# Seven layer-norm roots per sequence: their first guess from ScalarE's exp(-ln/2) instead of VectorE's bit trick, with one Newton step, and new places in the issue order

### Which function is being tuned?

```python
def _layer_norm(x, gamma, beta):
    mu = jnp.mean(x, axis=-1, keepdims=True)
    var = jnp.mean(jnp.square(x - mu), axis=-1, keepdims=True)
    return (x - mu) * jax.lax.rsqrt(var + LN_EPS) * gamma + beta
...
h = _L0_tok_ref(x, ...)                                   # one norm inside
h = h + _L0_attn_ref(_layernorm(h, axis=-1), ...)         # norm, norm of the norm, norm of y
h = h + _L0_ffn_ref(_layernorm(h, axis=-1), ...)          # product keys, top 16, gathered keys and values
h = h + _L1_attn_ref(_layernorm(h, axis=-1), ...)
h = h + _L1_ffn_ref(_layernorm(h, axis=-1), ...)
```

### What does the change do?

The inverse root's guess is now made by two ScalarE instructions, ln(variance + epsilon) and exp(-0.5 x), and VectorE does one Newton step where it did three after an integer guess. Each root signals its variance to ScalarE and waits for the guess; a new `yield` parts the two halves on VectorE. The tables of ScalarE are now loaded by hand: one set that holds exponential and logarithm, and one for Gelu. The mixer and the after part have scratch tiles of their own for the norms. The exponential of the selected scores is written in place. All ticks are new; those of TensorE's parts are shown, cut.

```diff
-    "PE mixer": (7.81, 14.8, 14.8, 25.12, 28.81, 34.84, 40.83, 43.84, 53.62, 68.84, 108.46, 110,),
-    "PE dense": (5.79, 12.76, 12.76, 12.76, 17.23, 17.23, 17.23, 18.05, 22.16, 22.98, 22.98, 22.98, 24.39, 25.91,
-        25.91, 25.91, 25.91, 25.91, 31.54, 34.02, 34.02, 36, 36, 36, 40.23, 40.23, 42.65, 42.77, 44.58, 49.62, 52.16,
-        59.47, 59.47, 66.41, 67.89, 69.21, 72.14, 84.08, 84.54, 86.37, 86.37, 95.66, 102.86, 102.86, 102.86, 105.66,
-        105.66, 107.82, 107.82, 107.82, 109.85, 109.85, 109.85, 110, 110, 110, 110, 110, 110, 110, 110, 110, 110,
...
+    "PE mixer": (10.23, 10.23, 17.32, 22.11, 33.79, 35.58, 40.63, 42.84, 65.81, 77.78, 86.89, 109.08,),
+    "PE dense": (4.51, 15.35, 16.09, 17.86, 17.86, 17.86, 17.86, 17.86, 20.15, 20.15, 27.78, 27.99, 31.85, 32.16,
+        32.16, 32.16, 32.5, 33.3, 33.3, 33.3, 33.82, 34.08, 35.7, 36.27, 38.75, 38.88, 38.88, 39.08, 40.94, 48.38,
+        50.7, 58.69, 67.07, 67.07, 67.07, 73.4, 82.48, 86.24, 88.61, 91.8, 103.66, 106.64, 109.05, 109.05, 109.97,
+        109.97, 109.97, 109.97, 109.97, 109.97, 109.97, 110, 110, 110, 110, 110, 110, 110, 110, 110, 110, 110, 110,
+        110, 110, 110, 110,),
...
-    "PE after": (0, 6.88, 10.88, 15.72, 15.72, 20.3, 23.29, 28.45, 35.21, 35.21, 39.68, 40.87, 46.47, 52.15, 68.05,
-        70.54, 70.63, 83.4, 94.63,),
...
+    "PE after": (0, 4.56, 13.76, 16.99, 19.33, 21.9, 30.78, 33.1, 34.06, 34.71, 39.27, 42.79, 45.7, 66.92, 72.73,
+        78.1, 80.61, 87.93, 89.1,),
...
-ROOT_GUESS = float(0x5F3759DF)
-NEWTON_STEPS = 3
+EXP_AND_LN, GELU = "natural_log_exp_and_others", "gelu_and_others"
+MIXER_ROOTS, AFTER_ROOTS = 5, 2
...
+        expo = shifted
...
                 weave(*parts)
+                at_end()
...
+            tables = [None]
+
+            def use(name):
+
+                if tables[0] != name:
+                    nc.scalar.preload_act_table_set(name)
+                    tables[0] = name
+
+            def root_guess(part, n, which, variance):
+
+                w = norms[part]
+                count = value(act, (n - 1) * (MIXER_ROOTS if part == "mixer" else AFTER_ROOTS) + which + 1)
+                act.wait_ge(params_landed, 16)
+                act.wait_ge(var_ready[part], count)
+                use(EXP_AND_LN)
+                nc.scalar.activation(w["log"][:, :], variance, ACT.Ln, bias=eps_col[:, :])
+                act.drain()
+                nc.scalar.activation(w["guess"][:, :], w["log"][:, :], ACT.Exp, scale=-0.5).then_inc(guess_ready[part], 1)
+
+            use(EXP_AND_LN)
             act.wait_ge(params_landed, 16)
             nc.scalar.activation(neg_a[:, :], par("a_log"), ACT.Exp).then_inc(a_ready, 1)
...
+                use(GELU)
                 nc.scalar.activation(igh_t[:, :], A[:, 256:384], ACT.Gelu, bias=par("b_ig"))
...
+                use(GELU)
                 nc.scalar.activation(fused[:, :], B[:, 0:D], ACT.Gelu).then_inc(fused_taken, 1)
+                for which, variance in enumerate((norms["mixer"]["mv"][:, 1:2], norms["mixer"]["mv"][:, 1:2], var_n[:, :])):
+                    yield
+                    root_guess("mixer", n, which, variance)
...
+                use(GELU)
...
+                use(EXP_AND_LN)
...
+                use(EXP_AND_LN)
...
+                for which in (3, 4):
+                    yield
+                    root_guess("mixer", n, which, norms["mixer"]["mv"][:, 1:2])
...
+                root_guess("after", n, 0, norms["after"]["mv"][:, 1:2])
+                yield
...
+                root_guess("after", n, 1, norms["after"]["mv"][:, 1:2])
+                yield
...
+                    use(EXP_AND_LN)
...
+            each_sequence(act, "ACT", mixer, select, dense, sums, after, lambda: use(EXP_AND_LN))
...
-            def root_of(raw):
-
-                V.tensor_scalar(var[:, :], raw, EPS, None, ALU.add)
-                V.tensor_scalar(minus_half[:, :], raw, EPS, -0.5, ALU.add, ALU.mult)
-                done()
-                V.tensor_scalar(rstd[:, :].bitcast(I32), var[:, :].bitcast(I32), -0.5, ROOT_GUESS, ALU.mult, ALU.add)
-                done()
-                for _ in range(NEWTON_STEPS):
-                    V.scalar_tensor_tensor(newton[:, :], rstd[:, :], minus_half[:, :], rstd[:, :], ALU.mult, ALU.mult)
-                    done()
-                    V.scalar_tensor_tensor(rstd[:, :], newton[:, :], 1.5, rstd[:, :], ALU.add, ALU.mult)
-                    done()
-
-            def normalize(o, x, signal):
-
-                V.bn_stats(stats[:, :], x)
-                done()
-                V.bn_aggr(mv[:, :], stats[:, :])
-                done()
-                root_of(mv[:, 1:2])
-                ins = V.tensor_scalar(o, x, mv[:, 0:1], rstd[:, :], ALU.subtract, ALU.mult)
+            def root_of(part, n, which, raw):
+
+                w = norms[part]
+                V.tensor_scalar(w["minus_half"][:, :], raw, EPS, -0.5, ALU.add, ALU.mult)
+                yield
+                count = value(dve, (n - 1) * (MIXER_ROOTS if part == "mixer" else AFTER_ROOTS) + which + 1)
+                dve.wait_ge(params_landed, 16)
+                dve.wait_ge(guess_ready[part], count)
+                done()
+                V.scalar_tensor_tensor(w["newton"][:, :], w["guess"][:, :], w["minus_half"][:, :], w["guess"][:, :],
+                                       ALU.mult, ALU.mult)
+                done()
+                V.scalar_tensor_tensor(w["rstd"][:, :], w["newton"][:, :], 1.5, w["guess"][:, :], ALU.add, ALU.mult)
+                done()
+
+            def normalize(part, n, which, o, x, signal):
+                w = norms[part]
+                V.bn_stats(w["stats"][:, :], x)
+                done()
+                V.bn_aggr(w["mv"][:, :], w["stats"][:, :]).then_inc(var_ready[part], 1)
+                done()
+                yield from root_of(part, n, which, w["mv"][:, 1:2])
+                ins = V.tensor_scalar(o, x, w["mv"][:, 0:1], w["rstd"][:, :], ALU.subtract, ALU.mult)
                 if signal is not None:
                     ins.then_inc(signal, 1)
...
                 yield
-                normalize(src[:, :], h0[:, :], None)
-                V.scalar_tensor_tensor(var_n[:, :], rstd[:, :], mv[:, 1:2], rstd[:, :], ALU.mult, ALU.mult)
-                done()
-                yield
-
-                root_of(var_n[:, :])
-                V.tensor_scalar(xn[:, :], src[:, :], rstd[:, :], None, ALU.mult).then_inc(xn_ready, 1)
+                yield from normalize("mixer", n, 1, src[:, :], h0[:, :], None)
+                w = norms["mixer"]
+                V.scalar_tensor_tensor(var_n[:, :], w["rstd"][:, :], w["mv"][:, 1:2], w["rstd"][:, :], ALU.mult,
+                                       ALU.mult).then_inc(var_ready["mixer"], 1)
+                done()
+                yield
+
+                yield from root_of("mixer", n, 2, var_n[:, :])
+                V.tensor_scalar(xn[:, :], src[:, :], w["rstd"][:, :], None, ALU.mult).then_inc(xn_ready, 1)
                 V.tensor_tensor(h0s[:, :], h0[:, :], src[:, :], ALU.add)
```

More of the change, by code:

```diff
@@ L45 @@
     "SP after": (82,),
[L46 to L52, removed]
@@ L53 @@
-    "ACT after": (5.6, 8.28, 15.67, 17.49, 26.45, 28.32, 31.11, 39.98, 39.98, 48.74, 55.61, 55.61, 56.78, 58.3,
[9 rows of a table removed]
[L63 to L69, removed]
@@ L70 @@
-    "DVE after": (4.63, 14.43, 16.54, 21.2, 24.42, 24.42, 36.62, 45.68, 48.87, 50.16, 52.5, 61.07, 61.94, 76.4,
-        95.33,),
+    "ACT mixer": (2.64, 17.75, 18.31, 19.4, 19.83, 21.62, 29.43, 30.49, 34.96, 40.91, 49.28, 63.82,),
+    "ACT select": (0, 47.51,),
+    "ACT dense": (1.01, 13.31, 14.4, 18.62, 19.44, 20.42, 24.35, 25.55, 28.02, 28.02, 28.02, 28.02, 30.4, 36.4,
+        38.88, 45.63, 49.87, 53.29, 56.93, 59.9, 76.95, 83.05, 83.55, 90.81, 98.56, 105.85, 105.85, 109.87, 110, 110,
+        110, 110, 110, 110,),
@@ new lines @@
+    "ACT sums": (10.79, 17.78, 17.78, 19.68, 25.54, 25.54, 27.12, 33.32, 37.8, 46.69, 49.22, 57.12, 66.04, 70.96,
+        79.05, 81.67, 88.53, 97.29, 97.29, 103.1,),
+    "ACT after": (12.95, 12.95, 15.89, 18.3, 24.64, 27.75, 28.63, 30.38, 38.9, 43.44, 48.35, 56.39, 59.58, 63.31,
[9 rows of a table added]
+    "DVE mixer": (14.38, 20.08, 20.08, 21.84, 21.84, 21.84, 21.98, 25.58, 29.73, 37.3, 40.2, 40.2, 43.23, 43.23,
+        46.12, 56.95, 56.95, 57.11, 60.25, 78.57,),
+    "DVE select": (0, 7.46, 8.61, 25.59, 33.78, 34.67, 34.67, 39.42, 41.13, 55.86, 59.81, 74.66, 74.66, 85.05, 90.18,
+        90.18, 96.9, 99.83,),
@@ L72 @@
+    "DVE dense": (3.64, 106.91,),
+    "DVE sums": (31.04, 36.56, 36.72, 45.99, 56.48, 64.75, 85.56, 85.56, 87.75, 87.75, 102.33, 102.33, 102.97,
+        102.97, 103.55, 103.55,),
+    "DVE after": (5.63, 11.57, 17.51, 23.44, 28.62, 30.48, 31.22, 34.76, 40.38, 40.38, 56.08, 56.45, 56.45, 63.43,
+        72.03, 74.71, 80.77,),
 }
@@ L178, in build_program @@
         tok_mask = sb("tok_mask", [T, 1])
[L179 to L182, removed]
```

(26 more changed lines are left out.)

### Where does the old version spend its time?

The page is one execution under the profiler, slowest core; times in us unless marked ns, Lnnn a source line. Parts: engine busy times, 40 slices in busy tenths (PEclk is TensorE's granted clock), DMA queues, the critical chain, the costliest instruction groups (busy, mean ns, idle before and its releaser), DMA issues.

```text
span 13826.1 us, 293376 instructions
## 1 busy us (share of the span) xinstructions
PE 12313.9 (89%) x72741; PEld 9076.1 (66%) x74018; DVE 11098.9 (80%) x54041; ACT 9505.2 (69%) x23680; POOL 8715.6 (63%) x8324
## 2 busy tenths in 40 slices
PE   5899988988899989998999899989998899889998
PEld 3666666666666666666666666666666666666666
DVE  6888888888888888888888887888788888888885
ACT  4666667666676667666667666767676676667766
POOL 4666666666666666666666666666666666666664
PEclk9888888898888888888888888888888888888888
DMA  2121122222212222112212221212122211212121
GB/s 63 43 43 42 41 43 42 42 40 42 43 42 40 42 43 43 40 42 43 43 40 42 42 43 41 41 43 42 41 41 42 43 42 41 42 43 43 40 42 34
DMA packets 293017, 583.42 MB, mean 42 GB/s; under 512 B 151616, under 2 KB 153792, under 8 KB 291008
## 3 DMA queue, kind: packets, MB, share of 16 engines
q0 software_dynamic: 268288, 547.36, 19.1%
q1 hardware_dynamic: 22976, 15.96, 0.4%
HBM read 558.59 MB, written 4.19 MB: 41 GB/s over the span
## 4 chain that ended last, share of the span: by engine, by line
PE 72%; DVE 16%; issue 5%; ACT 5%; DVEq 2%; DMA 0%; POOL 0%; ACTq 0%; another core or an unknown queue 0%; SPq 0%; POOLq 0%
PE bank L1038 26%; PE bank L1003 18%; PE bank L1008 6%; PE bank L996 6%; PE bank L901 3%; DVE top_i L1124 2%; DVE picked L1122 2%; DVE top_s L1118 2%; PE bank L857 2%; ACT kv L747 2%; DVEq L1054 1%; DVE top_s L1128 1%; PE bank L978 1%; PE bank L977 1%; DVE nmax L1399 1%
## 5 line engine op out<-in xcount | busy, mean ns | idle before, releaser
L542 POOL DMA_INDIRECT kv<-memory_table,rows x8192 | 8591.4, 1049 | 4889.3 <-DVE rows L1288 2431.1
L1038 PEld LDWEIGHTS bank<-table,wgt 128*128 128x128 f32 x32768 | 4504.6, 204 | 496.4 <-issue 68.7
L1038 PE MATMUL bank<-table,wgt 128*128 128x128 f32 x32768 | 4679.1, 289 | 6.6
L727 ACT ACTIVATE wgt<-bank 128x512 f32<-128x512 f32 x4096 | 2434.1, 594 | 2332.7 <-PE bank L1008 2329.7
L714 ACT ACTIVATE short<-bank,short_col 128x512 bf16<-128x512 f32 x4096 | 2793.1, 682 | 440.4 <-remote 440.4
L747 ACT ACTIVATE kv<-kv,weight 128x128 f32<-128x128 f32 x8192 | 2560.0, 394 | 0.0
L1003 PE MATMUL bank<-s_mid,sel 128*128 128x512 bf16 x4096 | 1664.8, 406 | 109.7 <-ACT wgt L727 41.7
L1003 PE MATMUL bank<-s_lo,sel 128*128 128x512 bf16 x4096 | 1656.3, 404 | 0.0
L1008 PE MATMUL bank<-short,push_down 128*128 128x512 bf16 x4096 | 1648.6, 402 | 0.3 <-ACT short L714 0.3
L996 PE MATMUL bank<-stair,sel 128*128 128x512 bf16 x3843 | 1553.1, 404 | 0.0
L1003 PE MATMUL bank<-s_hi,sel 128*128 128x512 bf16 x3072 | 1239.7, 404 | 264.7 <-DVE s_lo L1362 167.5
(11 more groups left out here) (277 smaller groups left out, 18817.7 us busy)
## 6 DMA issues: line engine op xcount, KB each, us to landing
kv<-memory_table,rows POOLq DMA_INDIRECT x8192
out<-h SPq DMA_DIRECT2D x128, 32.0 KB, 1.4
feat<-feature_table,feat_idx POOLq DMA_INDIRECT x128, 3.3
params_sb<-params SPq DMA_DIRECT2D x1, 1944.5 KB, 10.1
kv<-params SPq DMA_DIRECT2D x1, 1280.0 KB, 5.9
sim<-tokens SPq DMA_DIRECT2D x1, 64.0 KB, 9.7
table<-memory_table SPq DMA_DIRECT2D x1, 0.5 KB, 31.5
```

The costliest lines, as they stand in the source:

```text
L542: pool.indirect_dma_start(kv[:, h, t, :], None, memory_table, bass.IndirectOffsetOnAxis(rows[k][:, h, t:t + 1], 0)).then_inc(kv_landed[h], 16)
L727: nc.scalar.activation(wgt[u % 2][:, :, :].rearrange("p c t -> p (c t)"), ps_s[:, :], ACT.Exp).then_inc(wgt_ready, 1)
L1038: ins = mm(ps_acc[:, h * T:(h + 1) * T], wgt[u % 2][:, j, :], table[:, h, c, :], start=(c == 0 and h == 0), stop=(c == CHUNKS - 1), skip_g ...
```

### How long did it take before?

| | us |
|---|---|
| median of 3 executions | 13816.07 (13812.11 to 13823.67) |
| profiled execution | 13827.97, its span 13826.1 |
| PE (TensorE) busy | 12313.9, 89% |
| DVE (VectorE) busy | 11098.9, 80% |
| ACT (ScalarE) busy | 9505.2, 69% |
| POOL (GpSimd) busy | 8715.6, 63% |
| chain of waits, by engine | PE 72%, DVE 16%, issue 5%, ACT 5% |
| mean granted TensorE clock | 0.886 of full speed |
| ScalarE's table loads | 506 (252 + 128 + 126), 1283 ns each |

### Faster or slower?

Run time went down by 4.1%.

The kernel after takes 13248.6 us (median of 4 runs, 13235.04 to 13265.67) against 13816.6 us, a ratio of 0.9589 with a 95% interval of 0.9572 to 0.9606: 568 us or 4.1% less. The profiled execution took 13249.24 us, its span is 13247.4 us, and the mean granted TensorE clock is 0.939 where it was 0.886. The forecast was 13640 us.

A forecast was written before the change was run, and what follows sets the result against it. The prediction took TensorE, busy 89% of the span, to bound the kernel. Net 1.0 us a sequence plus 0.4 us for the clock, 1.4 x 128 = 180 us off, gave 13640 us, range 13400 to 13890.

The forecast's parts named there:

- the clock term: On TensorE at the round change: a granted clock that dips less, worth 0.4 us more a sequence.
- VectorE's relief at nothing: Shorter roots take some 1,390 us off VectorE; half lost to ScalarE round trips, little of the saving on TensorE's path.
- The wait for Gelu: TensorE's fusing product waits for ScalarE's Gelu; new ticks should remove perhaps half of the 3.3 us wait.
- The wait for the softmax: Probability transposes come ahead of the first weight-dependent dense step, adding a TensorE wait of about 1 us.
- The cost of ScalarE's part: ScalarE gets 1,792 one-column instructions at about 203 ns, 364 us, and has room; table loads stay about four a sequence.
- The way to the other side: Softmax and guesses precede exponentials in ScalarE's queue; TensorE waits 2 us more per sequence, giving 14070 us; slower: 0.26.

### Why was the prediction right in direction and wrong in size?

The times of the eight kernels side by side, busy and idle TensorE from the profiled spans:

| roots | issue order | us | TensorE busy | idle | clock |
|---|---|---|---|---|---|
| VectorE, 3 Newton steps | old (the kernel before) | 13816.6 | 12313.9 | 1512 | 0.886 |
| VectorE, 1 step | old | 13560.2 | 12036.9 | 1521 | 0.903 |
| ScalarE's guess, 1 step | old | 14095.8 | 12048.8 | 2041 | 0.915 |
| VectorE, 3 steps | new | 13964.0 | 11917.7 | 2034 | 0.944 |
| VectorE, 1 step | new | 13274.7 | 11823.8 | 1436 | 0.936 |
| ScalarE's guess, 1 step | new (the kernel after) | 13248.6 | 11787.0 | 1460 | 0.939 |
| ScalarE's guess, 1 step | new, TensorE's round start as before | 13804.1 | 12090.6 | 1703 | 0.917 |
| VectorE, 3 steps | old, 8 products added in the Gelu wait | 13708.7 | 12270.3 | 1443 | 0.908 |

"Old" and "new" are the places of all steps in the engines' streams. The kernels in the new order, and the one with ScalarE's guess in the old, also have the change's scratch tiles, its tables loaded by hand and its exponential in place.

**The main cause.** The gain of 568 us comes from two parts that only work together: an issue order in which TensorE does less of its work at the lower clock, and a root on VectorE that is short enough to follow that order. The order alone made the kernel slower by 140 us against the 13824.3 us of the kernel before run beside it (ratio 1.0104); the shorter root alone, in the old order and without ScalarE, made it faster by 264 us (0.9812); both together, still without ScalarE, 543 us faster (0.9609). The sum of the parts would be 124 us, so about 419 us is what each gives the other. In the profile the gain reads as TensorE's busy time, 12313.9 to 11787.0 us for the same 72741 products, at a granted clock of 0.939 against 0.886, with the idle time all but unchanged (1512 and 1460 us). TensorE was busy 2570 us at the lower clock level before and 1197 us after. At the full level the difference would take half as long, so the clock is worth some 690 us; some 160 us by which the products run longer for other reasons stand against it (estimates from the busy time at each level in the two traces).

**The step that failed: the clock term.** The forecast gave the clock 0.4 us a sequence, 51 us. TensorE's busy time fell by 526.9 us, ten times that. The forecast read off the profile that the clock falls to 0.64 at the change of rounds, and then priced the change by the gaps it would close. But the gaps were not closed, they were moved: the clock cost stands in the products behind a gap, where one of 512 columns takes 0.63 us instead of 0.38 for many microseconds. The clearest case is the 16 products of values and probabilities of each sequence. With TensorE's old round start they stand right behind a gap and take 423 ns each, in all five kernels that have it; in the three others they stand behind three units of the dense part and take 273 ns, which is 223 us less in all. That the clock is a price of its own was shown on the kernel before: with eight added products, their results overwritten, in its 3.3 us wait for Gelu it took 13708.7 us, 0.8% less than without them, at a clock of 0.908. The Trainium skill, "TensorE: Matmul & The Clock Gate", section "HAM oscillation — how this bites in real kernels", describes a wait that returns at every tile and makes each tile start at the slow clock; by that rule a gap costs more than its own length, and the 423 ns against 273 agree.

**The second step that failed: VectorE's relief at nothing.** The forecast took 1,390 us off VectorE, gave half back for trips through ScalarE, and put none of the rest into its sum, as little of it would lie on TensorE's path. Some 964 of the 1,390 us were busy time and the rest gaps behind drains; the busy time fell by 852 us, and the waits for guesses were 419.6 us. But with one Newton step in place of three and nothing else changed, the kernel before took 13560.2 us, 264 us less, which is more than the whole gain that was forecast; its idle time did not change (1521 us), its clock rose to 0.903. In the new order the two steps decide between 13964.0 and 13274.7 us, 689 us: with the slower roots TensorE waits 518 us for normalized tiles. Adding up parts one by one, as the forecast did, can't find this.

**The wait for Gelu.** The forecast had half of 3.3 us a sequence going away. All of it went (420.8 to 7.2 us).

**The wait for the softmax.** The forecast had about 1 us a sequence being added. It was 4.0 us (10.6 to 527.8 us in all). So the two waits together grew by 104 us. The forecast took 1.0 us a sequence, 128 us, from the idle time, though half of 3.3 less 1 is only 0.65. Idle time fell by 52 us all the same, because waits went that the forecast did not name: that of the value products for their probabilities (134.4 to 0.9 us), and those of the score products of the two attention layers (122.6 to 26.3 and 93.3 to 0.7), while smaller ones grew. That part of the direction was luck.

**The cost of ScalarE's part.** Table loads stayed at four a sequence, as said (509 to 513). The 1,792 small instructions took 445.5 us rather than 364, since the logarithm takes 294 ns and not 203.

**The way to the other side.** The forecast's rival, TensorE waiting behind ScalarE's queue, is real but not in this order: with ScalarE's guesses in the old order the kernel took 14095.8 us, and TensorE's wait for the exponentials of the dense part went from 99.5 to 532.2 us.

**What stays open.** Which property of the new order keeps the clock up is not shown. That it is the shape of the gaps, close together and with dense work behind them, is read from the timelines of one round change; no run changed the shape alone. The mean clock does not order the kernels by itself either: it is taken over idle time too, and the new order with three Newton steps has the highest (0.944) and yet 94 us more busy time than with one. With only TensorE's start of the round put back the kernel after took 13804.1 us, at a clock of 0.917. That shows that this piece of the order is needed, but not that it would do without the rest, since ScalarE's and VectorE's streams were placed for it. The scratch tiles, the tables loaded by hand and the exponential in place were never run by themselves, so what is put down to the order in the sum above holds for the order with them; with them kept and only the ticks put back, the kernel after took 14095.8 us, so the ticks alone decide over 847 us there. And between the guess by ScalarE (0.9589) and the bit trick with one step (0.9609) the intervals overlap; the guess is there to make the roots more exact with one Newton step, and not a source of speed that these runs can tell.

### What carries over to other kernels?

In a kernel whose engines each run one fixed stream, an order and the durations that it was placed for belong together: time a change of one with the other re-placed, and price neither alone. Where the granted clock falls at a recurring gap, look at the length of the products behind it, and count that as part of the gap's cost; here TensorE's gaps summed to nearly the same in both kernels, and its products took 527 us less. Look also at which products stand there: 16 of them cost 3.65 us a sequence right behind a gap and 1.90 us a little later. When the work on a helper engine gets shorter, ask which order that makes possible.

### What did the runs show of the hardware?

Added work can shorten a kernel: eight products of 512 columns in one wait of each sequence, 246.1 us in all, took 0.8% off the whole, while the granted clock rose from 0.886 to 0.908. A product of 512 columns starts its successor after 0.43 us in the slow stretch (7113.53 to 7113.95 in the timeline of the kernel after) and after 0.22 us in the fast one (7126.98 to 7127.19): the levels of 1.2 and 2.4 GHz. The clock was at the lower one for 3153 us of the kernel before and for 1621 us of the kernel after. On ScalarE, a logarithm of one column with a bias tile took 294 ns where the exponential of one column took 203; no run parts the function from the bias.
